# Reordered attention loop, a split probability copy in its last tiles, and a gate in eight products instead of twelve

### What is the reference?

```python
# x (4,1024,512), ctx (4,64,512); S2=64 keys, H=16 heads of DK=32
q = split_heads(layernorm(x) @ Wq.T + bq); k = split_heads(ctx @ Wk.T + bk); v = split_heads(ctx @ Wv.T + bv)
scores = (einsum('bhqd,bhkd->bhqk', q, k) * tau + delta) / sqrt(DK)
x = x + merge_heads(softmax(scores) @ v) @ Wo.T + bo
n = layernorm(x)
shared = silu(n @ sh_up_w + sh_up_b) @ sh_down_w + sh_down_b
logits = n @ gate_w.T                      # 8 experts
topk_w, topk_i = top_k(softmax(logits), 2) # weights normalised to sum 1
y = sum over the two experts e of topk_w * (silu(n @ up_w[e] + up_b[e]) @ down_w[e] + down_b[e])
out = x + y + shared
```

### What was edited?

In the attention loop, ScalarE makes the weight parts ahead of the query output instead of behind the copy of `oT` (tiles 0 to 25), and in tile 0 the wait for a stored row stands behind that copy. SyncE issues four fills instead of eight ahead of the loop, and only the values of batch 0; the others follow tile by tile. In tiles 26 to 31 the copy of the probabilities is made in two halves, and TensorE starts on the high half. GpSimd splits the weight ahead of its query part. The gate takes, for each of four blocks of the contraction, one product of the high part with both parts of the gate (16 columns) and one of the low part with the high part (8 columns); the two sums stand side by side and VectorE adds them once for all tiles in the routing.

```diff
@@ space
+        logit_parts = att(TILES * 2 * E).rearrange("p (t h e) -> p t h e", t=TILES, h=2)
...
-        FIRST_FILLS, SECOND_FILLS = 8, 11
+        FIRST_FILLS, SECOND_FILLS = 4, 12
...
-        gate_ps = psum[:, 4, VW:VW + E]
+        gate_ps = psum[:, 4, VW:VW + 2 * E].rearrange("p (h e) -> p h e", h=2)
@@ SyncE, ahead of the loop
-                for f in range(FIRST_FILLS // 2):
+                for f in range(FIRST_FILLS):
                     fill(f)
                 sp.wait_ge(ln1_done, TB + 1)
                 sp.dma_start(xin[:, 0, :], x[TB + 2]).then_inc(xin_loaded[0], 16)
                 place_values(0)
-                for f in range(FIRST_FILLS // 2, FIRST_FILLS):
-                    fill(f)
+                sp.wait_ge(xlo_done, TB + 1)
+                store_x(sp, TB)
                 sp.wait_ge(ln1_done, TB + 2)
                 sp.dma_start(xin[:, 1, :], x[TB + 3]).then_inc(xin_loaded[1], 16)
-                for m in range(TB, TB + 2):
-                    sp.wait_ge(xlo_done, m + 1)
-                    store_x(sp, m)
+                sp.wait_ge(xlo_done, TB + 2)
+                store_x(sp, TB + 1)
@@ SyncE, in the loop
-                    if n == 1:
-                        place_values(1)
-                    if 2 <= n < 2 + FILLS - FIRST_FILLS:
-                        fill(FIRST_FILLS + n - 2)
+                    if 1 <= n < B:
+                        place_values(n)
+                    if 1 <= n < 1 + FILLS - FIRST_FILLS:
+                        fill(FIRST_FILLS + n - 1)
@@ ScalarE
-                    act.activation(logits[:, m, :], gate_ps, ACT.Copy, scale=1.0 / WSCALE).then_inc(logits_ready, 1)
+                    act.activation(logit_parts[:, m], gate_ps, ACT.Copy, scale=1.0 / WSCALE).then_inc(logits_ready, 1)
...
-                    act.activation(pT, probT_ps, ACT.Copy).then_inc(pT_ready, 1)
+                    if n <= LAST_Q:
+                        act.activation(pT, probT_ps, ACT.Copy).then_inc(pT_ready, 1)
+                    else:
+                        act.activation(pT[:, HI], probT_ps[:, HI], ACT.Copy).then_inc(pT_ready, 1)
+                        act.wait_ge(pturn_lo, n - LAST_Q)
+                        act.activation(pT[:, LO], probT_ps[:, LO], ACT.Copy).then_inc(pT_lo_ready, 1)
...
+                    if n <= LAST_Q:
+                        weight_parts(n)
                     if q < TILES:
                         q_out(q, 4 * (q // KB) - 4)
                     if 1 <= n <= LAST_Q:
                         n_hi(n - 1)
-                    if n == 0:
-                        x_hi(TB + 2)
-                    if m < TILES:
+                    if m < TILES and n >= 1:
                         guess_1(m % 2, m - TB)
                     if n > LAST_Q:
                         weight_parts(n)
                     act.wait_ge(oturn_done, n + 1)
                     act.activation(oT, turn16_ps, ACT.Copy).then_inc(oT_ready, 1)
-                    if n <= LAST_Q:
-                        weight_parts(n)
-                    else:
+                    if n > LAST_Q:
                         guess_2(n)
+                    if n == 0:
+                        x_hi(TB + 2)
+                        guess_1(m % 2, m - TB)
@@ GpSimd
+                    if n < TILES:
+                        pool.wait_ge(wst_hi, n + 1)
+                        pool.tensor_tensor(early_weights(n, LO), wstage[:, n % 2, :], early_weights(n, HI), ALU.subtract
+                                           ).then_inc(wst_split, 1)
                     if n + KB + 2 < TILES:
                         q_lo(n + KB + 2)
...
-                    if n < TILES:
-                        pool.wait_ge(wst_hi, n + 1)
...
@@ VectorE, routing
+                    step(dve.tensor_tensor(logits, logit_parts[:, :, HI, :], logit_parts[:, :, LO, :], ALU.add))
@@ TensorE
-                    split_products(pe, gate_ps, lambda part, k: nT[:, m % 2, part, k, :],
-                                   lambda part, k: gate[:, part, k, :]).then_inc(gate_done, 1)
+                    for k in range(KB):
+                        pe.matmul(gate_ps, nT[:, m % 2, HI, k, :], gate[:, :, k, :], start=(k == 0), stop=False,
+                                  skip_group_check=True)
+                        last = pe.matmul(gate_ps[:, HI, :], nT[:, m % 2, LO, k, :], gate[:, HI, k, :], start=False,
+                                         stop=(k == KB - 1), skip_group_check=True)
+                    last.then_inc(gate_done, 1)
...
-                    transposes(pe, probT_ps, phl[:, m % 2], PAIRS).then_inc(pturn_done, 1)
+                    if m <= LAST_Q:
+                        transposes(pe, probT_ps, phl[:, m % 2], PAIRS).then_inc(pturn_done, 1)
+                    else:
+                        for h, done in ((HI, pturn_done), (LO, pturn_lo)):
+                            for r in range(PAIRS):
+                                last = pe.transpose(probT_ps[:, h, r, :], phl[:, m % 2, h, r * P:(r + 1) * P], ident)
+                            last.then_inc(done, 1)
...
-                    if n % (2 * TB) == 0:
-                        pe.wait_ge(vblk_ready, 16 * 8 * (n // (2 * TB) + 1))
+                    if n == 0:
+                        pe.wait_ge(vblk_ready, 16 * 4)
+                    elif n == TB:
+                        pe.wait_ge(vblk_ready, 16 * 4 * B)
...
+                    else:
+                        for r in range(PAIRS):
+                            for i in (HI, LO):
+                                pe.matmul(att_ps[:, r, 0:VW], pT[:, HI, r, :], vblk[:, i, n // TB, r, :],
+                                          start=(i == HI and r % 4 == 0), stop=False, skip_group_check=True)
+                        pe.wait_ge(pT_lo_ready, n - LAST_Q)
+                        for r in range(PAIRS):
+                            mm = pe.matmul(att_ps[:, r, 0:VW], pT[:, LO, r, :], vblk[:, HI, n // TB, r, :],
+                                           start=False, stop=(r % 4 == 3), skip_group_check=True)
```

More of the change, by code:

```diff
@@ L131, in build_program @@
         zero_row = att(ROW)
+        logit_parts = att(TILES * 2 * E).rearrange("p (t h e) -> p t h e", t=TILES, h=2)
+        assert cuts["att"] <= (PLACES - 2) * PLACE_W
         cuts["att"] = (PLACES - 2) * PLACE_W
@@ L320, in build_program @@
             sem("pturn_done"), sem("pT_ready"), sem("att_done"), sem("head_steps"))
+        pturn_lo, pT_lo_ready = sem("pturn_lo"), sem("pT_lo_ready")
         olo_done, oturn_done, oT_ready, proj_done = (
@@ L499, in _, with place_values @@
                         sp.dma_start(kblk[r, h, :, :, j * SK:(j + 1) * SK], k_parts[r, h]).then_inc(kblk_ready, 16)
[L500 to L507, removed]
-                for f in range(FIRST_FILLS // 2):
+                def place_values(b):
+                    sp.wait_ge(v_split, b // 2 + 1)
+                    src = slice(b % 2 * SK, (b % 2 + 1) * SK)
+                    for j in range(2):
+                        r, c = slice(j * SK, (j + 1) * SK), slice(j * DK, (j + 1) * DK)
+                        for h in range(2):
+                            sp.dma_start(vblk[r, h, b, :, c], v_parts[src, h, b // 2, :, c]).then_inc(vblk_ready, 16)
+                for f in range(FIRST_FILLS):
                     fill(f)
@@ L937, in _ @@
                         n_lo(n - 1)
-                    if n < TILES:
-                        pool.wait_ge(wst_hi, n + 1)
-                        pool.tensor_tensor(early_weights(n, LO), wstage[:, n % 2, :], early_weights(n, HI), ALU.subtract
-                                           ).then_inc(wst_split, 1)
                     if n > LAST_Q:
@@ L1596, in _ @@
                         pe.wait_ge(logits_ready, n - 3)
[L1597 to L1600, removed]
+                    if n <= LAST_Q:
+                        for r in range(PAIRS):
+                            for k, (h, i) in enumerate(PRODUCTS):
+                                mm = pe.matmul(att_ps[:, r, 0:VW], pT[:, h, r, :], vblk[:, i, n // TB, r, :],
+                                               start=(k == 0), stop=(k == 2))
+                    else:
[4 more added lines that the diff above has]
+                        pe.wait_ge(pT_lo_ready, n - LAST_Q)
+                        for r in range(PAIRS):
+                            mm = pe.matmul(att_ps[:, r, 0:VW], pT[:, LO, r, :], vblk[:, HI, n // TB, r, :],
+                                           start=False, stop=(r % 4 == 3), skip_group_check=True)
                     mm.then_inc(att_done, 1)
```

### What did one profiled run look like?

How to read it: one execution, slowest core, us unless ns; L and a number is a source line. 1 busy time by engine, 2 the same in 40 slices (tenths; PEclk the granted TensorE clock), 3 DMA queues, 4 the chain that set the end, 5 groups by cost and what they waited for, 6 DMA issues and landing times.

```text
span 1020.5 us, 22864 instructions
## 1 busy us (share of the span) xinstructions
PE 940.0 (92%) x8250; PEld 619.0 (61%) x8250; DVE 585.0 (57%) x1071; ACT 520.7 (51%) x931; POOL 485.2 (48%) x413
## 2 busy tenths in 40 slices
PE   4979999999999768999979999999999999999994
PEld 3435555555556445666757776767666666767672
DVE  5879898989877765775545543333333333333332
ACT  4667888888888765634434532323232332323230
POOL 6467777777776553257845103323232323323232
PEclk9989999999999998999989999999999999999998
DMA  9688998899986446479998657667666666666653
GB/s 318 194 237 226 278 284 198 260 271 295 267 248 167 124 135 197 156 259 349 373 380 268 232 127 108 105 106 100 114 97 107 102 100 107 104 107 103 110 77 50
DMA packets 233008, 189.85 MB, mean 186 GB/s; under 512 B 169795, under 2 KB 170310, under 8 KB 232774
## 3 DMA queue, kind: packets, MB, share of 16 engines
q1 hardware_dynamic: 213424, 144.56, 51.2%
q0 software_dynamic: 17792, 42.74, 22.0%
q10 hardware_dynamic: 1686, 1.09, 0.4%
HBM read 61.30 MB, written 91.40 MB: 150 GB/s over the span
## 4 chain that ended last, share of the span: by engine, by line
PE 64%; DVE 12%; ACT 9%; DMA 8%; issue 3%; POOL 2%; SPq 1%; DVEq 0%; ACTq 0%; POOLq 0%
PE psum L457 56%; DMA arena<-in_ffn_w 4%; ACT arena L768 3%; PE psum L449 3%; PE psum L1441 2%; PE psum L1599 1%; DMA arena<-in_wqT 1%; DVE arena L1180 1%; ACT arena L790 1%; DMA out<-arena 1%; PE psum L1444 1%; DVE small L1183 1%; DVE arena L1371 1%; ACT arena L648 1%; DVE psum L1193 1%
## 5 line engine op out<-in xcount | busy, mean ns | idle before, releaser
L457 PE MATMUL psum<-arena 128*128 128x256 f16 (+3 forms) x5496 | 764.8, 300 | 20.0 <-ACT arena L740 11.0
L457 PEld LDWEIGHTS psum<-arena 128*128 128x128 f16 (+1 forms) x5496 | 473.2, 98 | 281.9 <-issue 15.9
L1013 POOL DMA_INDIRECT out<-arena x78 | 121.0, 1551 | 323.5 <-DVE arena L1427 323.2
L862 ACT ACTIVATE arena<-arena 128x512 f32 x78 | 56.2, 722 | 172.0 <-DVE arena L1427 172.0
L1409 DVE CAST arena<-arena 128x512 f16<-128x512 f32 x78 | 33.3, 427 | 163.2 <-ACT arena L847 163.2
L847 ACT ACTIVATE arena<-psum,small 128x256 f32<-128x256 f32 x156 | 65.4, 470 | 114.3 <-PE psum L457 114.3
L1427 DVE SCALAR_TENSOR_TENSOR arena<-psum,arena 128x512 f32<-128x512 f32 x78 | 58.6, 751 | 95.6 <-PE psum L457 93.8
L449 PE MATMUL psum<-small,arena 128*128 128x128 f16 x1104 | 78.2, 219 | 5.4 <-POOL arena L881 2.3
L886 POOL TENSOR_TENSOR arena<-arena 128x1024 f16<-128x1024 f32 x32 | 68.0, 2126 | 25.9 <-ACT arena L667 25.9
L992 POOL DMA_INDIRECT sorted_rows<-arena x64 | 66.0, 1031 | 18.6 <-issue 9.7
L449 PEld LDWEIGHTS psum<-small,arena 128*128 128x128 f16 x1104 | 63.9, 98 | 17.2 <-issue 9.1
(11 more groups left out here) (156 smaller groups left out, 985.5 us busy)
## 6 DMA issues: line engine op xcount, KB each, us to landing
sorted_rows<-arena SPq DMA_DIRECT2D x26, 804.0 KB, 5.3
arena<-in_ffn_w SPq DMA_DIRECT2D x72, 256.0 KB, 4.1
xrows<-arena SPq DMA_DIRECT2D x32, 512.0 KB, 3.0
arena<-in_x SPq DMA_DIRECT2D x56, 256.0 KB, 4.3
arena<-xrows SPq DMA_DIRECT2D x32, 256.0 KB, 6.2
out<-arena SPq DMA_DIRECT2D x32, 256.0 KB, 5.2
x_parts<-arena SPq DMA_DIRECT2D x24, 256.0 KB, 3.3
arena<-xrows POOLq DMA_DIRECT2D x18, 256.0 KB, 6.5
```

Of the source, the lines that this page charges most:

```text
L457: last = eng.matmul(dst, lhs(a, k), rhs(c, k), start=(n == 0), stop=(n == 3 * KB - 1))
L862: act.activation(wbias[:, u, :], downb[:, bass.ds(place, 1), :].rearrange("p o n -> p (o n)"), ACT.Copy, scale=slot_meta[:, n % NMETA, u, ...
L1013: pool.indirect_dma_start(out=out[:, :], out_offset=bass.IndirectOffsetOnAxis(ap=slot_meta[:, n % NMETA, u, 0:1].bitcast(U32), axis=0), in ...
```

### How long did it take before?

| | before |
|---|---|
| times, us | 1028.82, 1022.64, 1025.76 (median 1025.76) |
| profiled execution, us | 1022.18 (span 1020.5) |
| mean granted TensorE clock | 0.984 |
| busy: PE, DVE, ACT, POOL | 92%, 57%, 51%, 48% |
| busy in 100 to 150 us, of 50 us: PE, DVE, ACT, POOL | 47.28, 44.85, 44.01, 38.10 |
| busy in 600 to 1020 us, of 420 us: PE, DVE, ACT, POOL | 406.68, 146.13, 121.47, 120.99 |

### What was predicted before the run?

VectorE was taken to bound tiles 1 to 20 and TensorE tiles 21 to 25; 4 + 0.5 + 2.5 + 1 - 0.5 = 7.5 us off 1025.8 gave 1018 us, range 1010 to 1025.

### What happened to the run time?

Change in run time: +0.61%.

The changed kernel is slower: 1030.74 us median of nine runs (1024.52 to 1038.57) against 1025.58 us (1021.31 to 1028.82) for the kernel before on the same chip. The ratio is 1.0061, with a 95% interval from 1.0034 to 1.0088. The profiled execution took 1028.79 us (span 1027.1), before 1022.18 (span 1020.5).

The account below looks back on a forecast made before the run.

Parts of the forecast that it names:

- That VectorE sets the middle turn, and that TensorE's and ScalarE's shorter waits there are only slack: Middle of the attention loop: VectorE runs without gaps except a 0.6 us round trip, 10.42 us a tile; other waits become slack.
- That the change leaves VectorE's work there alone, so these turns give about 0: Tiles 1 to 20 of the attention loop: VectorE's work is unchanged, so they give about 0.
- Tile 0, 4 us: Start of the attention loop: VectorE gets back 4 us lost to TensorE's slow products and a wait for a row.
- The gate in turns 21 to 25, 0.5 us: Tiles 21 to 25, set by TensorE: eight gate products take about 0.1 us less than twelve, 0.5 us in all.
- The added sum in the routing: Routing, behind the attention loop: the added sum costs under 0.5 us.
- Copying the probabilities in two halves in tiles 26 to 31, 2.5 us, and 1 us of clock: Tiles 26 to 31: products run under the second half's copy, about 0.4 us a tile, 2.5 us; perhaps 1 us from a clock dip.
- The way to the other side that was named: Attention loop: fills and values moved in delay VectorE's row loads on busy DMA queues, 1030 us; slower had chance 0.04.

### Why was the prediction wrong?

The forecast was 1018 us, 7.5 us faster than before. It came out 5.2 us slower (1030.74 against 1025.58 us, ratio 1.0061). The main cause is the middle of the attention loop: VectorE's turn grew from 10.42 to 10.74 us in 18 turns, because GpSimd's weight split, moved together with ScalarE's weight parts, now runs over VectorE's row norm and stretches it from 0.55 to 0.97 us. With that split cut to 32 of 512 columns the norm took 0.55 us again and the turn fell from 10.75 to 10.32 us, with nothing else in the loop touched.

- **That VectorE sets the middle turn, and that TensorE's and ScalarE's shorter waits there are only slack.** Right. ScalarE's idle time ahead of the query output fell from 31.1 to 4.7 us and TensorE's wait for the probabilities from 15.5 to 3.1 us, and no turn became shorter. The gate alone, put into the kernel before, left turns 2 to 20 at 198.05 us (198.06 before).
- **That the change leaves VectorE's work there alone, so these turns give about 0.** This is the step that failed. Its instructions stayed the same, but their lengths depend on what GpSimd does at that moment. A turn became longer by 0.42 us at the row norm and by 0.12 us ahead of the sum that needs TensorE's projection, and shorter by 0.22 us at the other norm, which was 0.77 us on average under GpSimd's work before and is 0.55 now: 0.32 us a turn. The Trainium skill, "SBUF — State Buffer", section "Who interferes with whom", states that VectorE in its two-port modes, which `tensor_scalar` can enter, and GpSimd take turns at a shared pair of ports, each for a whole instruction, and that the later one stands still. The trace agrees in that the norm didn't end before GpSimd did: it started at 208.04 us, GpSimd's split ended at 208.74, and the norm ended 0.27 us behind that. It doesn't show a full standstill, as the norm takes 0.55 us alone. The warning was in the profile before: one norm took 0.55 us in all 32 cases and the other, the same operation on the same shape, 0.55 to 1.15.
- **The placing of the values.** The forecast's sum had no term for it. Moved into turns 1 to 3, the last of the values held ScalarE's weight parts for 2.7 us in turn 4, which took 12.64 instead of 10.50 us. Placed as before, the turn took 10.74. Together with the point above this is 8.0 us (206.04 - 198.06).
- **Tile 0, 4 us.** Right in mechanism, too large in size: ScalarE's wait of 5.42 us behind the fills went away, and 2.6 us were gained (29.75 to 27.18). TensorE still stood idle for 4.30 us there and again ran twelve products at a lower clock, in 3.88 instead of 2.75 us, and VectorE's row norm was already stretched in turn 1.
- **The gate in turns 21 to 25, 0.5 us.** Right: 48.61 to 48.11 us. The added sum in the routing, forecast at under 0.5 us, took 0.43.
- **Copying the probabilities in two halves in tiles 26 to 31, 2.5 us, and 1 us of clock.** The turn fell by 0.41 us (9.78 to 9.37) where the clock was full, and the dip behind the last copy was won back: the next twelve products took 2.75 instead of 4.15 us. But neither reached the routing. What follows the loop hangs on two rows that are loaded behind the store of another, and that store waits for ScalarE to end the whole copy, which the halves don't shorten: the load was issued 4.29 us after the start of the last copy in halves and 4.24 us in one piece. TensorE, done earlier, waited 3.91 instead of 1.77 us for the rows and then ran 16 transposes and twelve products partly at a lower clock, so the stretch from there to the routing's first reduction grew by 2.5 us, from 13.43 to 15.95. With the copy in one piece the ratio was 1.0064 against 1.0061; these times alone wouldn't show 2 us. The mean granted clock of a whole run is 0.978 in the three kernels with the halves that were timed repeatedly (25 runs), and 0.979 to 0.980 in the three without them (54 runs): the halves won no clock on the whole.
- **The sum as measured.** -2.6 + 8.0 - 0.5 is +4.9 us, with the halves at 0, and the median moved by 5.2. The profiled pair shows 4.15 us more between the loop and the routing, and 2.0 us less in the four turns ahead; single traces scatter by 5 us from turn 26 to the routing (72.3 to 77.3), so this is no part of the cause by itself.
- **The way to the other side that was named: fills and values in the loop delay the rows that VectorE needs, 1030 us.** The time was met, but by another mechanism, so that is luck: no row load delayed VectorE. Of it only the placing of the values was seen, through ScalarE, with 1.9 us.

With ScalarE's weight parts, GpSimd's weight split and the placing of the values put back and the rest of the change kept, turns 2 to 20 took 197.77 us instead of 206.04, and the ratio to the kernel before was 1.0025 (0.9996 to 1.0053). By the medians most of the loss is gone; as the intervals of the two ratios overlap, its size rests on the turns. With GpSimd's order put back alone the overlap moved to the other norm, and turns 2 to 20 took 206.06 us. ScalarE's order put back alone wasn't run, and what the change to tile 0 is worth by itself wasn't timed.

### What carries over to other kernels?

On the engine that sets the pace, list not only its instructions but what its neighbour runs at that moment: a spread in the length of one and the same instruction (0.55 to 1.15 us here) can show an overlap that a reordering can make better or worse. A move on an engine with slack is free only if it doesn't put work over the pacing engine; putting GpSimd's order back without ScalarE's moved the overlap from one norm to the other and gained nothing. And time saved on TensorE ahead of a load is only saved if the load, and the store that stands before it, start earlier as well.

### What did the runs show of the hardware?

- A float32 norm of 128 x 512 on VectorE took 0.55 us alone and up to 1.52 us when GpSimd's subtraction of the same size (1.16 us) started at about the same time. In one overlap each of three kernels (before, changed, and with GpSimd's order put back) it ended 0.27 to 0.28 us behind GpSimd's instruction, even where it had started 0.07 us ahead of it. A 32-column subtraction in the same place took 0.24 to 0.25 us and left it at 0.55.
- The eight products of the gate with 16 and 8 columns start about 0.026 us apart, as the twelve of 8 columns did: dropping four saved 0.1 us, though four of those left are twice as wide.
- An idle stretch of 3.6 to 3.9 us of TensorE was followed by a lower granted clock in five of five traces, one of 1.8 to 2.6 us at the same place in none of three. That is no threshold: in those three a wait of 2.0 to 2.6 us for the copy, with 24 short products behind it, stood ahead of the twelve products that took 4.15 to 4.41 instead of 2.75 us.
